# A graph network's message and root products: one fp32 product of 192 moving columns in place of two of 96

### What is the reference?

```
h = relu(layernorm(x))                       # 12500 x 96
for k in 1, 2:
    msg = (h @ W_msg)[src] + edge_attr @ W_edge
    agg = segment_max(msg, dst)              # 0 where a node has no edge
    h = leaky_relu(agg + h @ W_root + b)
out = x + h
```

### Which lines change?

The weights of messages and root are already side by side in one tile, `Wmo` (97 x 192), whose last row is zero in the message half and the bias in the root half. One product per tile now uses all of it. Its 192 results lie together, two tiles to a bank, so a group fills two banks as before, but each bank holds messages and root products of two tiles, and each copy is cut in two.

```diff
+        def half_of(t, g, h):
+            return t[:, bass.ds(g * GT + h * 2, 2), :]
+
+        def both(s, h):
+            return bank[4 + 2 * h + s % 2][0:NP, 0:4 * D].rearrange("p (t d) -> p t d", t=2)
...
-                nc.scalar.copy(group_of(OWN, g), narrow(6 + s % 2))
-                nc.scalar.copy(group_of(R, g), narrow(4 + s % 2)).then_inc(s_pe[2], 1)
+                for h in range(2):
+                    nc.scalar.copy(half_of(OWN, g, h), both(s, h)[:, :, D:2 * D])
+                nc.scalar.copy(half_of(R, g, 0), both(s, 0)[:, :, 0:D])
+                nc.scalar.copy(half_of(R, g, 1), both(s, 1)[:, :, 0:D]).then_inc(s_pe[2], 1)
...
-                per_node(6 + s % 2, featA[s % 2], Wmo[k][:, D:2 * D])
-                per_node(4 + s % 2, featA[s % 2], Wmo[k][0:D, 0:D], s_pm[k])
+                for t in range(GT):
+                    at = t % 2 * 2 * D
+                    last = nc.tensor.matmul(bank[4 + 2 * (t // 2) + s % 2][0:NP, at:at + 2 * D],
+                                            featA[s % 2][:, t * NP:(t + 1) * NP], Wmo[k][:, :], start=True, stop=True)
+                last.then_inc(s_pm[k], 1)
...
-                copy(group_of(OWN, g), narrow(6 + s % 2))
-                copy(group_of(R, g), narrow(4 + s % 2)).then_inc(s_pe[1], 1)
+                for h in range(2):
+                    copy(half_of(OWN, g, h), both(s, h)[:, :, D:2 * D])
+                copy(half_of(R, g, 0), both(s, 0)[:, :, 0:D])
+                copy(half_of(R, g, 1), both(s, 1)[:, :, 0:D]).then_inc(s_pe[1], 1)
```

More of the change, by code:

```diff
@@ L911, in transpose_nodes @@
                 last.then_inc(done, 1)
[L913 to L919, removed]
             def chain_tails(k):
```

### What did one profiled run look like?

One profiled execution on the slowest core, in us unless ns is written; L12 is line 12 of the kernel. 1 busy time (PEld: TensorE's weight loads), 2 busy tenths in 40 slices (PEclk: granted clock), 3 DMA queues, 4 the chain that ended last, 5 costly groups with the idle time before them and its releaser, 6 DMA issues.

```text
span 10573.4 us, 222228 instructions
## 1 busy us (share of the span) xinstructions
PE 7458.6 (71%) x52427; PEld 5091.3 (48%) x52427; DVE 6480.1 (61%) x14239; ACT 2021.0 (19%) x3206; POOL 6674.4 (63%) x6473
## 2 busy tenths in 40 slices
PE   4999999997666666666666665666666666666662
PEld 4999999995533333333333333433333333333331
DVE  7999999994555555555555554455555555555554
ACT  5777777774400000000000000100000000000000
POOL 3333333331177777777777777777777777777777
PEclk7999999998577887887887887687887887887886
DMA  1000000001033333333333333333333333333332
GB/s 39 12 12 12 13 13 13 13 12 42 27 100 98 98 98 98 98 98 98 98 99 98 97 99 88 83 99 99 97 99 98 97 100 98 97 99 99 98 98 79
DMA packets 523482, 796.56 MB, mean 75 GB/s; under 512 B 234378, under 2 KB 350416, under 8 KB 523040
## 3 DMA queue, kind: packets, MB, share of 16 engines
q0 software_dynamic: 206016, 319.42, 15.1%
q10 hardware_dynamic: 91808, 310.46, 7.6%
q1 hardware_dynamic: 225594, 165.98, 5.9%
HBM read 468.82 MB, written 327.92 MB: 75 GB/s over the span
## 4 chain that ended last, share of the span: by engine, by line
POOL 52%; PE 25%; issue 19%; DVE 2%; DMA 1%; ACT 1%; POOLq 0%; DVEq 0%; ACTq 0%; SPq 0%
POOL lower L693 52%; PE psum L956 15%; PE psum L947 7%; PE psum L916 1%; PE psum L910 1%; DMA lower<-states,lidx 0%; PE psum L1000 0%; DMA arena<-in_dst 0%; PE psum L1001 0%; POOL lower L702 0%; PE psum L964 0%; PE psum L963 0%; POOLq L691 0%; DVE XA L1123 0%; DVE lower L1240 0%
## 5 line engine op out<-in xcount | busy, mean ns | idle before, releaser
L693 POOL DMA_INDIRECT lower<-table,idx x5864 | 5601.1, 955 | 2173.4 <-issue 1803.0
L1369 DVE TENSOR_TENSOR lower<-lower,psum 128x384 f32<-128x384 f32 x1564 | 773.0, 549 | 3133.5 <-DMA lower<-table,idx 2925.2
L1048 PE MATMUL psum<-arena,work 125*128 125x384 bf16 x9600 | 1857.9, 362 | 1164.6 <-DVE work L1339 1164.6
L1048 PE MATMUL psum<-arena,lower 125*128 125x384 bf16 x5760 | 1235.9, 387 | 1383.4 <-DVE lower L1339 1383.4
L1048 PEld LDWEIGHTS psum<-arena,work 125*128 125x128 bf16 x9600 | 1018.8, 107 | 2033.9 <-DVE work L1339 1219.3
L1377 DVE SCALAR_TENSOR_TENSOR lower<-lower,mask 128x96 f32<-128x96 f32 x5728 | 1837.2, 321 | 204.8 <-DVE lower L1377 1.0
L1048 PEld LDWEIGHTS psum<-arena,lower 125*128 125x128 bf16 x5760 | 645.1, 114 | 2003.4 <-DVE lower L1339 1440.1
L792 ACT ACTIVATE mask<-same 128x12 f32 (+1 forms) x522 | 70.8, 206 | 7264.0 <-DVE carry L1381 7207.9
L682 POOL DMA_INDIRECT sums_dram<-total,sidx x123 | 302.8, 2462 | 1461.3 <-ACT total L784 1447.0
L1240 DVE TENSOR_TENSOR lower<-ramp_p,arena 128x4096 bf16<-128x4096 bf16 x492 | 1126.4, 2289 | 62.3 <-PE psum L947 41.5
L1029 PE MATMUL psum<-We,lower 128*128 128x384 f32 x3124 | 1062.3, 490 | 79.7 <-DVE lower L1369 71.2
(11 more groups left out here) (220 smaller groups left out, 4462.8 us busy)
## 6 DMA issues: line engine op xcount, KB each, us to landing
states<-lower ACTq DMA_DIRECT2D x520, 576.0 KB, 2.9
lower<-table SPq DMA_DIRECT2D x8320, 0.4 KB
lower<-table ACTq DMA_DIRECT2D x8320, 0.4 KB
lower<-in_ea_main SPq DMA_DIRECT2D x520, 192.0 KB, 2.4
lower<-table,idx POOLq DMA_INDIRECT x5864
srcbc<-in_src_pe SPq DMA_DIRECT2D x256, 62.5 KB
XA<-in_x SPq DMA_DIRECT2D x10, 840.0 KB
idx<-in_src SPq DMA_DIRECT2D x520, 6.0 KB
```

What stands on the lines that cost most here:

```text
L693: pool.indirect_dma_start(out=gbuf[b][:, n, :], out_offset=None, in_=table[:, :], in_offset=bass.IndirectOffsetOnAxis(ap=idx[b][:, n:n + 1 ...
L1048: last = nc.tensor.matmul(to, one_hot[e][j][:, r, :], of, start=g == 0 and m == 0, stop=g == PG - 1 and m == 2)
L1369: tt(rows, rows, bank[b % 2 * QG + q][:, 0:n * D], ALU.add).then_inc(s_qadd[k], 1)
```

### What were the times without the change?

| what | before |
|---|---|
| time of the profiled execution | 10575.18 us |
| its span | 10573.4 us |
| PE busy | 7458.6 us (71%) |
| DVE busy | 6480.1 us (61%) |
| POOL busy | 6674.4 us (63%) |
| share of the chain that ended last: POOL L693, the gathers of the edge passes | 52% |
| ... PE L916, message and root products | 1% |
| ... PE L910, transposes | 1% |
| first stretch, first product to last copy | 2763 to 2866 us |
| second stretch | 6593 to 6726 us |
| L1468, L1469 copies of a group (DVE), one | 0.557 us, 0.548 us |
| L842, L843 copies of a group (ACT), one | 0.479 us, 0.484 us |

### What was predicted before the run?

TensorE at 1.2 GHz bounds the first stretch, then VectorE once the clock rises; GpSimd's fetches bound the second. Saving 52 us, less about 3, plus about 0.5 in the second stretch's tail, gave 10529 us, between 10512 and 10564.

### What happened to the run time?

Run time went down by 0.59%.

The kernel after took 10515.26 us (median of 4 runs, 10514.12 to 10518.97) against 10577.99 us (10577.71 to 10580.59): 62.7 us less, a ratio of 0.9941 with a 95% interval of 0.9924 to 0.9958. The profiled execution took 10515.13 us, its span is 10513.4 us.

A forecast was written before the change was run, and what follows sets the result against it.

The forecast's parts named there:

- The weights, not the moving columns, set the pace of the narrow passes: First stretch, TensorE: passes 0.207 us each, paced by 125 columns of weights; their 96 moving columns would need only 0.16 us.
- A wide group costs 2.56 us at 1.2 GHz in place of 3.31: First stretch, TensorE: 8 passes with 192 moving columns at 0.32 us replace 16 passes; a group takes 3.39 us.
- the 19 us that the prediction named for a clock that stays low: First stretch at 1.2 GHz: 25 groups each save 0.76 us, 19 us in all, hence 10559 us.
- The clock rises with the wide passes: First stretch, the likelier case: TensorE goes to 2.4 GHz and needs about 1.7 us a group.
- The prediction's reason, that the new passes stream all the time: First stretch: gapless wide passes bring 2.4 GHz, as edge products streaming 384 columns had 1.00 within some 5 us.
- VectorE then limits a group to about 2.0 us, and 2.1 us a group are saved, 52 us: First stretch at 2.4 GHz: VectorE's 0.66 us copy, four of 0.36 us overlapping by 0.08, and waits; 25 x 2.1 us saved.
- About 3 us go to the start and to the two extra copies: First stretch: about 3 us off the saving, for the start and two extra copies behind the last group.
- In the second stretch the fetches set the pace, at 5.4 us a group, and 0.5 us is gained: Second stretch: GpSimd's four fetches a group, 1.35 us each, against TensorE's 4.15 us; only the tail gains.
- The strongest rival, slower copies holding TensorE up: First stretch: four strided VectorE and ScalarE copies delay TensorE 0.4 us a group over 25 groups, 10588 us; slower: chance 0.03.

### Why was the prediction right, and where a term was off?

The main cause: in the first stretch of 25 groups, one ahead of the first convolution's edge pass, TensorE ran at a granted clock of 0.50 (1.2 GHz) with the narrow products and runs at 1.00 (2.4 GHz) with the wide ones. With only the clock changed, by eight unused products put ahead of the stretch while all narrow products stayed as they were, the kernel took 10527.25 us in place of 10577.94: 50.7 of the 62.7 us. A group went from 4.15 to 2.15 us by it. At that clock the wide products take 1.76 us a group, 0.39 us less again. In the traces the first edge pass begins 57.2 us earlier with the wide products and 49.0 us earlier with the eight unused ones, so this is worth 8.2 us, and the second stretch gives 2.5 us by its milestones. That adds up to 61.4 of the 62.7 us.

Point by point:

- **The weights, not the moving columns, set the pace of the narrow passes.** Right. Passes 0.207 us apart had 96 moving columns and 125 columns of weights, and the transposes' passes, with 125 moving columns and 96 columns of weights, took the same time. At the high clock this holds again: a pass takes 2.15 us / 20 = 0.108 us on average with narrow products, and 2.18 / 20 = 0.109 us with products padded by a third, to 128 moving columns. The Trainium skill, page "TensorE: Matmul & The Clock Gate", section "LDWEIGHTS (loading the stationary operand)", gives the time of a load in nanoseconds as about the number of weight columns divided by 1.2. The trace agrees that the time goes by the columns (the load of 96 columns at 6575 us in the kernel before took 0.16 us at a clock of 0.50, while 125 columns paced the passes at 0.207 us), but an estimate by the page's figure for 125 columns is 0.104 us, half of what was measured, and the measurement decides.
- **A wide group costs 2.56 us at 1.2 GHz in place of 3.31.** Right: the only group of the first stretch that ran wholly at that clock took 2.57 us, and in the second stretch the products' busy stretch fell from 3.67 to 2.92 us. By itself that would have given the 19 us that the prediction named for a clock that stays low. No run had wide products at the low clock in the whole first stretch, so the 19 us stay an estimate.
- **The clock rises with the wide passes.** Right, and the decisive step. It rose between three and four microseconds after the first wide product began, and stood at 1.00 from 2768 to 2808 us. That fewer passes were the reason is excluded: with 16 passes kept and each padded from 96 to 128 moving columns, nothing saved, the clock rose too and the kernel took 10526.03 us. That the new places in PSUM and the four copies had a part is excluded as well: with them and narrow products it took 10577.06 us, at 0.50. The same page's section "Part 1: The HAM clock gate (the "warmup" mystery)" says that the low clock is the default state and activity releases it. The traces agree as to the direction; yet with narrow products TensorE stayed at 0.50 while it showed as busy in 40.00 of 40 us. The prediction's reason, that the new passes stream all the time, fits the padded kernel, but narrow passes that came in at the high clock kept it, so what in the stream of passes makes the clock rise stays open.
- **VectorE then limits a group to about 2.0 us, and 2.1 us a group are saved, 52 us.** This term was mis-sized: a group takes 1.76 us, so 2.39 us are saved, 59.8 us over 25 groups and 7.8 us more than forecast. The four copies were priced at 0.36 us with 0.08 us of overlap, 1.2 us together, and waits were put on top. They took 1.07 us, one starting 0.27 us after another, and there were nearly no waits: VectorE was busy for 39.07 of 40 us. That VectorE is the limit is not shown: TensorE's own 1.74 us a group leave as little room.
- **About 3 us go to the start and to the two extra copies.** About right: the first edge pass begins 57.2 us earlier, 2.6 us less than the 59.8 us. A part of it is the first wide group, still at 1.2 GHz, which took 3.40 us against 4.14 before.
- **In the second stretch the fetches set the pace, at 5.4 us a group, and 0.5 us is gained.** Half wrong. The 5.4 us came from a count of fetches in a window that ended some 5 us after the last of them; a group's four fetches came every 5.21 us. TensorE's 4.15 us a group was carried over from the first stretch, where the next group's transposes stand ahead of this group's products. In the second they stand behind, and each group has its own wait for ScalarE's copy inside: 1.04 us of transposes, 0.78 us of waiting and 3.67 us of products, overlapping a little, made 5.28 us. So TensorE, not the fetches, set the pace by a little; it fell 2.0 us behind, and the last group waited for the one before it. With wide products that backlog is gone: from the last fetch to the first gather of the edge pass it is 13.1 us in place of 15.8, so 2.7 us, of which 0.75 us is that the last group's own products are shorter.
- **The strongest rival, slower copies holding TensorE up.** It did not come about; VectorE had 24 us of idle time in 40 before, and even in 1.76 us a group its work just fits.

The forecast of 10529 us was 13.7 us too high, and the 10515.26 us lie near the lower end of the range from 10512 to 10564 us: the saving a group in the first stretch was put 7.8 us too low and the second stretch about 2 us too low. Some 3 us more the traces do not place, as the two traced executions lie 60.0 us apart and the medians 62.7.

### What carries over to other kernels?

Read the granted clock of a stretch before counting its passes: a stretch that is busy throughout at 0.50 may have nearly a factor of two waiting (4.15 to 2.15 us a group here), and it may be had by a few unused products in idle time ahead of it, or by moving more columns a pass, without saving any work. Where two operations have the same stationary operand and neighbouring moving ones, join them first when the weight load sets their pace. Then take an engine's time for a group from the stretch in question, since another order of the same instructions (5.28 against 4.15 us here) can decide which engine is the limit.

### What did the runs show of the hardware?

- The state of the clock depended on how it was entered. The same narrow fp32 passes ran for 100 us at 0.50 when TensorE came to them at 0.50, and for 50 us at 1.00 when 16 passes of 192 moving columns stood ahead of them.
- With every narrow pass padded from 96 to 128 moving columns, the same stretch ran at 0.99 in place of 0.50, with 366 passes in 40 us in place of 195. At the high clock the 32 columns cost next to nothing: 0.109 in place of 0.108 us a pass.
- Halving a PSUM copy on VectorE from 384 to 192 columns lowers the single record only from 0.56 to 0.35 us, but copies in a row start 0.27 us apart. From the start of the first to the end of the last, four halves took 1.15 us against 1.02 us for the two whole ones.
